# A routing search over the two 16-bit halves of the keys instead of over their 32 bits

### What is the reference?

```python
logits = x @ Wr + br
top_vals, top_idx = jax.lax.top_k(logits, TOPK)
w = jax.nn.softmax(top_vals, axis=-1)
...
key_mat = jnp.where(flat_idx[None, :] == jnp.arange(E)[:, None], w_flat[None, :], NEG)
kv, ki = jax.lax.top_k(key_mat, cap)
valid = kv > NEG / 2
tok = flat_tok[ki]
gate = jnp.where(valid, w_flat[ki], 0.0)
xe = x[tok]
...
```

### Which lines change?

The key is mapped to a whole number of the same order (for negative ones the lower 31 bits are flipped) and split into a signed upper half and a lower half of 16 bits, both held as float32. Eight rounds of two bits search the upper half; eight more search the lower one, over values in which keys with another upper half lie outside the range. The lower half is scaled by 2 to the -16, so it lies in 0 to 1. The counts are stored as bf16 (they are at most 128), and the product takes the bf16 matrix that was there for other use. The next three candidates come as one sum each over four parts: the old candidate plus a constant, made while the product runs, and a step for each of the three sums that reaches 320. The number of search rounds is 16 as before. The side work keeps its order relative to TensorE's products.

```diff
+UNASSIGNED_HIGH = float((int.from_bytes(struct.pack(">f", UNASSIGNED), "big") ^ 0x7fffffff) - 2 ** 32 >> 16)
...
+        HALF_ROUNDS = 8
+        steps = [[4.0 ** (7 - n) * unit for n in range(HALF_ROUNDS)] + [0.0] for unit in (1.0, 2.0 ** -16)]
+        lowest = (-2.0 ** 15, 0.0)
...
-        same_expert_f = sb("same_expert_f", [P, P])
...
-        digits = sb("digits", [P, 15, 3], I32)
-        candidates = sb("candidates", [P, 3], I32)
-        counts = sb("counts", [P, 3])
...
+        to_next = sb("to_next", [P, 2, HALF_ROUNDS, 3])
+        candidates = sb("candidates", [P, 2, 3])
+        parts = sb("parts", [P, 2, 3, 4])
+        counts = sb("counts", [P, 3], BF16)
...
-                const(V.tensor_scalar(same_expert_f[:], col_expert[:], pe_of, None, ALU.is_equal))
...
-                    const(V.memset(flips[:, c:c + 1], c + 1))
+                    const(V.memset(one_two_three[:, c:c + 1], c + 1.0))
...
-                for r in range(15):
-                    const(V.tensor_scalar(digits[:, r], flips[:], 2 * (14 - r), None, ALU.logical_shift_left))
+                for half in range(2):
+                    for n in range(HALF_ROUNDS):
+                        const(V.tensor_scalar(to_next[:, half, n], one_two_three[:], steps[half][n + 1] - steps[half][n], None,
+                                              ALU.mult))
...
-            V_first = (-(2.0 - 2.0 ** -23), 0.0, 2.0)
+            def search(half, keys_of):
+
+                link(V.tensor_scalar(candidates[:, 0], one_two_three[:], steps[half][0], lowest[half], ALU.mult, ALU.add))
+                for n in range(HALF_ROUNDS):
+                    r = HALF_ROUNDS * half + n
+                    now, then = n % 2, (n + 1) % 2
+                    for c in range(3):
+                        ins = V.tensor_scalar(junk[:, c], keys_of[:], candidates[:, now, c:c + 1], 0.0,
+                                              ALU.is_ge, ALU.add, accum_out=counts[:, c:c + 1])
+                    ins.then_inc(counted, 1)
+                    link(V.tensor_tensor(parts[:, now, :, 3], candidates[:, now], to_next[:, half, n], ALU.add), False)
+                    between_rounds(r - 1)
+                    dve.wait_ge(summed, r + 1)
+                    link(V.tensor_scalar(parts[:, now, :, 0:3], small[:, 0:3].unsqueeze(1).to_broadcast([P, 3, 3]),
+                                         float(CAP), steps[half][n], ALU.is_ge, ALU.mult))
+                    link(V.tensor_reduce(candidates[:, then], parts[:, now], AX.X, ALU.add))
+
             dve.wait_ge(keys_ok, 1)
-            for c in range(3):
-                ins = V.tensor_scalar(junk[:, c], keys_flat[:], V_first[c], 0.0, ALU.is_ge, ALU.add,
-                                      accum_out=counts[:, c:c + 1])
-            ins.then_inc(counted, 1)
-            dve.wait_ge(summed, 1)
-            link(V.tensor_scalar(junk3[:], small[:, 0:3], float(CAP), 0.0, ALU.is_ge, ALU.add,
-                                 accum_out=digit[:, 0:1]))
-
-            link(V.tensor_scalar(prefix[:, 0:1], digit[:, 0:1], 2.0, -1.0, ALU.is_lt, ALU.mult), False)
-            link(V.tensor_scalar(digit[:, 1:2], digit[:, 0:1], 1.0, None, ALU.is_equal), False)
-            link(V.tensor_scalar(digit[:, 2:3], digit[:, 0:1], 3.0, None, ALU.is_equal))
-            link(V.tensor_tensor(digit[:, 3:4], digit[:, 1:2], digit[:, 2:3], ALU.add))
-            link(V.tensor_scalar(flips[:, 0:1], digit[:, 3:4], 2.0 ** 30, None, ALU.mult))
-            link(V.tensor_tensor(prefix[:, 1:2], prefix[:, 0:1], flips[:, 0:1], ALU.bitwise_xor))
-            link(V.tensor_tensor(candidates[:], digits[:, 0], prefix[:, 1:2].to_broadcast([P, 3]), ALU.bitwise_xor))
-            ROUNDS = 15
-            for r in range(ROUNDS):
-                for c in range(3):
-                    ins = V.tensor_scalar(junk[:, c], keys_flat[:], candidates[:, c:c + 1].bitcast(F32), 0.0,
-                                          ALU.is_ge, ALU.add, accum_out=counts[:, c:c + 1])
-                ins.then_inc(counted, 1)
-                old, new = (r + 1) % 2, r % 2
-                if r + 1 < ROUNDS:
-                    link(V.tensor_tensor(next_prefix[:], digits[:, r + 1], prefix[:, old:old + 1].to_broadcast([P, 3]),
-                                         ALU.bitwise_xor), False)
-                between_rounds(r)
-                dve.wait_ge(summed, 2 + r)
-                link(V.tensor_scalar(junk3[:], small[:, 0:3], float(CAP), 0.0, ALU.is_ge, ALU.add,
-                                     accum_out=digit[:, 0:1]))
-                link(V.tensor_scalar(flips[:, 0:1], digit[:, 0:1], 2.0 ** (2 * (14 - r)), None, ALU.mult))
-                if r + 1 < ROUNDS:
-                    link(V.tensor_tensor(candidates[:], next_prefix[:], flips[:, 0:1].to_broadcast([P, 3]),
-                                         ALU.bitwise_xor), False)
-                link(V.tensor_tensor(prefix[:, new:new + 1], prefix[:, old:old + 1], flips[:, 0:1], ALU.bitwise_xor))
-            threshold = prefix[:, (ROUNDS - 1) % 2:(ROUNDS - 1) % 2 + 1].bitcast(F32)
-
-
-            link(V.tensor_scalar(above[:], keys_flat[:], threshold, 0.0, ALU.is_gt, ALU.add, accum_out=stats[:, 0:1]), False)
-            link(V.tensor_scalar(equal[:], keys_flat[:], threshold, 0.0, ALU.is_equal, ALU.add, accum_out=stats[:, 1:2]), False)
-            link(V.tensor_scalar(stats[:, 2:3], threshold, UNASSIGNED / 2, None, ALU.is_gt))
+            bits = keys_flat[:].bitcast(I32)
+            link(V.tensor_scalar(key_bits[:, 0], bits, 31, 1, ALU.arith_shift_right, ALU.logical_shift_right))
+            link(V.tensor_tensor(key_bits[:, 1], bits, key_bits[:, 0], ALU.bitwise_xor))
+            link(V.tensor_scalar(key_bits[:, 2], key_bits[:, 1], 16, None, ALU.arith_shift_right), False)
+            link(V.tensor_scalar(key_bits[:, 3], key_bits[:, 1], 16, 16, ALU.logical_shift_left, ALU.logical_shift_right))
+            link(V.tensor_copy(key_high[:], key_bits[:, 2]), False)
+            link(V.tensor_scalar(key_low[:], key_bits[:, 3], 2.0 ** -16, None, ALU.mult))
+            search(0, key_high)
+            link(V.tensor_copy(high_threshold[:], candidates[:, 0, 0:1]), False)
+            link(V.tensor_scalar(key_rest[:, 0], key_high[:], candidates[:, 0, 0:1], 1.0, ALU.subtract, ALU.min))
+            link(V.scalar_tensor_tensor(key_rest[:, 1], key_rest[:, 0], -1.0, key_low[:], ALU.max, ALU.add))
+            search(1, key_rest[:, 1])
+            threshold = candidates[:, 0, 0:1]
+
+
+            link(V.tensor_scalar(above[:], key_rest[:, 1], threshold, 0.0, ALU.is_gt, ALU.add, accum_out=stats[:, 0:1]), False)
+            link(V.tensor_scalar(equal[:], key_rest[:, 1], threshold, 0.0, ALU.is_equal, ALU.add, accum_out=stats[:, 1:2]), False)
+            link(V.tensor_scalar(stats[:, 2:3], high_threshold[:], UNASSIGNED_HIGH, None, ALU.is_gt))
             V.tensor_copy(stats_bf[:, 0:2], stats[:, 0:2]).then_inc(counted, 1)
-            dve.wait_ge(summed, 2 + ROUNDS)
+            dve.wait_ge(summed, 1 + 2 * HALF_ROUNDS)
...
-                mm(small[:, 0:3], same_expert_f[:], counts[:]).then_inc(summed, 1)
+                mm(small[:, 0:3], same_expert[:], counts[:]).then_inc(summed, 1)
```

More of the change, by code:

```diff
@@ L2 @@
+import struct
 from contextlib import ExitStack
@@ L155, in xattn_moe @@
         junk3 = sb("junk3", [P, 3])
-        digits = sb("digits", [P, 15, 3], I32)
-        candidates = sb("candidates", [P, 3], I32)
-        counts = sb("counts", [P, 3])
[L159 to L162, removed]
+        key_bits = sb("key_bits", [P, 4, P], I32)
+        key_high = sb("key_high", [P, P])
+        key_low = sb("key_low", [P, P])
+        key_rest = sb("key_rest", [P, 2, P])
+        one_two_three = sb("one_two_three", [P, 3])
+        to_next = sb("to_next", [P, 2, HALF_ROUNDS, 3])
+        candidates = sb("candidates", [P, 2, 3])
+        parts = sb("parts", [P, 2, 3, 4])
+        high_threshold = sb("high_threshold", [P, 1])
+        counts = sb("counts", [P, 3], BF16)
         above = sb("above", [P, P])
@@ L1039, in _ @@
             V.tensor_copy(stats_bf[:, 2:3], stats[:, 6:7]).then_inc(counted, 1)
-            dve.wait_ge(summed, 3 + ROUNDS)
+            dve.wait_ge(summed, 2 + 2 * HALF_ROUNDS)
             link(V.tensor_copy(stats[:, 7:8], small[:, 0:1]))
```

### What did one profiled run look like?

The page is one execution under the profiler, slowest core; times in us unless marked ns, Lnnn a source line. Parts: engine busy times, 40 slices in busy tenths (PEclk is TensorE's granted clock), DMA queues, the critical chain, the costliest instruction groups (busy, mean ns, idle before and its releaser), DMA issues.

```text
span 322.2 us, 5312 instructions
## 1 busy us (share of the span) xinstructions
PE 243.0 (75%) x1809; PEld 161.7 (50%) x1809; DVE 188.4 (58%) x686; ACT 67.6 (21%) x143; POOL 96.6 (30%) x152
## 2 busy tenths in 40 slices
PE   0877889989999899899996985322232486999970
PEld 0644445566556575664653644311232374686840
DVE  5445273685766965858457575477787762035052
ACT  2101513323143133250421220000000003442200
POOL 4741101055440521425106133300000046226653
PEclk9999997999999999999997696555555555999996
DMA  7240100050050320400303003300009612201230
GB/s 228 57 151 3 54 0 2 2 150 4 2 183 2 101 83 0 166 0 2 132 0 130 2 3 130 130 0 1 0 13 328 216 35 81 82 36 67 66 124 26
DMA packets 20122, 22.51 MB, mean 70 GB/s; under 512 B 3934, under 2 KB 18524, under 8 KB 20092
## 3 DMA queue, kind: packets, MB, share of 16 engines
q1 hardware_dynamic: 17564, 17.15, 16.6%
q0 software_dynamic: 1296, 3.80, 3.7%
q10 hardware_dynamic: 1232, 1.18, 1.2%
HBM read 11.25 MB, written 10.88 MB: 69 GB/s over the span
## 4 chain that ended last, share of the span: by engine, by line
PE 57%; DVE 23%; issue 7%; POOL 5%; DMA 3%; ACT 2%; SPq 1%; DVEq 0%; POOLq 0%; ACTq 0%
PE bank_a L1132 17%; PE n_ps L1132 14%; PE t_ps L1132 14%; PE bank_b L1132 10%; DVE junk L1008 4%; DVE neg_max L746 3%; DVE k_quads L735 2%; DVE recip_rows L765 2%; POOL state_table L498 2%; DMA bias_rows<-in_L_xattn_wv_bias 1%; DVE z L797 1%; POOL out L506 1%; PE bank_a L1135 1%; POOL rs_y L515 1%; DMA state_rows<-state_table,target_row 1%
## 5 line engine op out<-in xcount | busy, mean ns | idle before, releaser
L584 ACT ACTIVATE probs<-t_ps 77x512 f32<-77x512 f32 x64 | 32.7, 591 | 49.7 <-PE t_ps L1132 49.7
L409 POOL TENSOR_TENSOR rs<-mv,eps 128x2 f32<-128x2 f32 x16 | 3.8, 238 | 125.0 <-DVE mv L787 77.9
L765 DVE RECIPROCAL recip_rows<-bank_b 128x256 f32<-128x256 f32 x15 | 26.4, 1757 | 24.4 <-PE bank_b L1132 21.6
L746 DVE TENSOR_REDUCE neg_max<-n_ps 128x8 f32<-128x616 f32 x32 | 25.3, 791 | 17.8 <-PE n_ps L1132 17.8
L1132 PE MATMUL n_ps<-counts,same_expert_f 128*128 128x3 f32 x32 | 9.4, 364 | 24.4 <-DVE junk L1008 24.3
L1132 PE MATMUL n_ps<-k_quads,q_t 64*128 64x308 f32 x128 | 25.9, 481 | 0.0
L483 POOL DMA_INDIRECT xe<-z_table,source_row x6 | 6.3, 1057 | 58.9 <-DVE target_row L1077 57.7
L1132 PE MATMUL n_ps<-w_sb,probs 128*128 128x256 f32 (+1 forms) x96 | 21.4, 381 | 0.0
L1132 PEld LDWEIGHTS n_ps<-counts,same_expert_f 128*128 128x128 f32 x32 | 8.0, 311 | 26.2 <-DVE junk L1008 25.8
L1132 PE MATMUL t_ps<-xe_t,w_sb 128*128 128x320 f32 x64 | 20.1, 478 | 1.0 <-ACT b_t L649 1.0
L1132 PE MATMUL t_ps<-q_t,k_quads 32*77 32x256 f32 x256 | 19.5, 422 | 0.0
(11 more groups left out here) (252 smaller groups left out, 456.8 us busy)
## 6 DMA issues: line engine op xcount, KB each, us to landing
w_sb<-in_L_ffn_W SPq DMA_DIRECT2D x4, 1024.0 KB, 9.7
x_in<-in_x SPq DMA_DIRECT2D x8, 256.0 KB, 2.7
z_table<-z SPq DMA_DIRECT2D x8, 256.0 KB, 2.2
state_table<-z SPq DMA_DIRECT2D x8, 256.0 KB, 2.5
state_table<-x_beta SPq DMA_DIRECT2D x8, 256.0 KB, 2.8
out<-base SPq DMA_DIRECT2D x8, 256.0 KB, 3.0
state_table<-state_rows SPq DMA_DIRECT2D x1, 640.0 KB, 3.2
mask_in<-in_mask_BxSxS_ik SPq DMA_DIRECT2D x8, 77.0 KB, 3.1
```

The source lines that it names most:

```text
L409: nc.gpsimd.tensor_tensor(rs[:], mv[:, :, 1], eps[:], ALU.add).then_inc(added, 1)
L584: nc.scalar.activation(probs[0:SK, g, j].rearrange("k s q -> k (s q)"), t_ps[0:SK, j], ACT.Exp).then_inc(e_exp, 1)
L746: V.tensor_reduce(neg_max[:, t, g], n_ps[:, :, 0:J * SK].rearrange("p i (m k) -> p i m k", k=SK), AX.X, ALU.max, negate=True).then_inc(s_m ...
L765: V.reciprocal(recip_rows[:], bank[:, S:2 * S]).then_inc(s_recip, 1)
```

### How long did it take before?

| | us |
|---|---|
| median of 3 runs (lowest to highest) | 323.06 (323.01 to 323.17) |
| the profiled execution, its own time | 324.01 |
| its span in the trace | 322.2 |
| busy PE / DVE / ACT / POOL in the span | 243.0 / 188.4 / 67.6 / 96.6 |

### Faster or slower?

The edit saved 2.5% of the run time.

The changed kernel takes 314.33 us (median of 4 runs, 312.07 to 316.41) against 323.12 us (4 runs, 323.01 to 323.34): a ratio of 0.975 with a 95% interval of 0.971 to 0.980, 8.8 us less. The profiled execution took 316.41 us, its span is 314.7 us.

The account below looks back on a forecast made before the run. The search's serial chain of VectorE counts, TensorE product and VectorE decision was taken to set the end. Savings of 11.2 us less costs of 3.0 and 1.3 gave 6.9 us net, hence 316.0 us, between 314.4 and 317.9.

Parts of the forecast that it names:

- 16 shorter rounds: Search loop: one-pass bf16 product saves 0.40 us and the two-step decision 0.28 us a round, 10.9 us over 16 rounds.
- the first decision: Start of the search: the odd first decision goes too, saving some 0.3 us.
- splitting and joining the keys: Around the search: 128x128 passes, each at most 0.29 us, and two short steps cost about 3.0 us.
- side work of VectorE that the product had hidden: Between search rounds: work formerly hidden under 0.67 us now has 0.27 us, so an estimated 1.3 us is exposed.
- the two costs: In and around the search: 3.0 us for splitting and joining keys, 1.3 us for exposed VectorE side work.
- The way to slower: Expert stage: lighter TensorE search work leaves the clock low, at least 20 us more, some 337 us; slower had chance 0.02.

### Why was the prediction right in its mechanism and a little low in its size?

**What was forecast.** 316.0 us, about 7 less than before: 10.9 from 16 shorter rounds and 0.3 from the first decision, less 3.0 for splitting and joining the keys and 1.3 for side work of VectorE that the product had hidden, 6.9 in sum. Measured were 314.33 us, 8.8 less, just under the range of 314.4 to 317.9. The search itself became 8.16 us shorter (35.91 to 27.75): the gain was forecast 0.5 us too high and the two costs 1.7 us too high, and the errors partly cancel.

**The main cause is the one-pass product.** With the float32 product put back into the changed kernel, the search took 33.92 us instead of 27.75; with the bf16 product alone in the kernel before, it took 29.74 instead of 35.91. Both give 6.17 us, three quarters of the gain. VectorE cannot decide before the sums are there, so the product's time was paid in each of the 16 rounds: in a round without long side work it went from 0.67 to 0.27 us between the last count and the decision. The trace shows two matmul records for a float32 product, each of about 0.36 us and overlapping to 0.60 in the chain, and one of 0.19 us for the bf16 one, all at a granted clock of 0.50, which is 1.2 GHz. It also lists a load of the 128x128 matrix with each product, 0.50 us in float32 and 0.10 in bf16; how much of the 0.40 us is that load and how much the product itself, no run separates. The Trainium skill (FP8 and Floating Point Precision, TensorE Precision Notes) gives a true float32 product four passes; the trace shows two records per product and can't show what happens inside one.

**The new keys and the decision by sums gave 1.99 us net** (29.74 to 27.75 us in the search). The decision fell from 0.66 to 0.40 us a round. With the longer decision of the first round gone that makes 4.4 us against the kernel with the bf16 product alone (15 rounds from 1.84 us to 1.585 on average, the first from 2.18 to 1.57). Against it stand 1.49 us for the split with the first candidates and 0.91 us for the seam between the two halves of the search: more than half of what the decision gains goes to the keys.

**The rounds were sized nearly right.** 0.68 us a round was forecast; 2.22 to 1.575 is 0.65. The first round with its longer decision went from 2.58 to 1.57. Together 15 x 0.65 + 1.01 = 10.7 us, where 11.2 was forecast.

**The mis-sized terms are the two costs.** Splitting and joining took 1.49 + 0.91 = 2.4 us instead of 3.0: the shifts and conversions took 0.14 to 0.23 us each in the chain, not the 0.29 of a pass with two tensor inputs that was used as the bound. And the side work cost about 0.17 us instead of 1.3. The forecast set the pieces against the 0.27 us gap that the product leaves and estimated what would stick out. In the trace the round with a copy of 0.37 us is still 1.58 us long: the step of the decision behind a piece of side work shows 0.10 us in the chain instead of 0.18, since the step starts before the copy has ended (237.50 against 237.58 us). Only the copy of 0.60 us stuck out: its round took 1.74 us. The Trainium skill (VectorE: DVE Perf Modes, The DRAIN you can't avoid) says that the next operation starts before the flush of the one ahead is over when nothing holds it; the trace agrees, with a small sum of 0.16 us of which only 0.07 shows in the chain ahead of the next piece. Balance: 10.7 - 2.4 - 0.17 = 8.1 us against 8.16 measured.

**The medians differ by 8.8 us, the search by 8.16, and the rest is scatter.** In the traces the attention ahead of the search took 209.9 to 213.3 us and the expert part behind it 72.4 to 73.7 us, in kernels whose code there is the same. The attention differs in its first 60 us: in the shortest trace the first product starts at 6.93 us instead of the 7.58 of the kernel before, and a stretch of low clock falls at another place. With the saved time put back as idle passes of 8.17 us the kernel took 322.56 us, a ratio of 0.999 (0.995 to 1.003) to the one before. A gain of 8 us here is known to a microsecond or two by the medians; the search stage alone repeats to a hundredth (27.75, 27.74 and 27.75 us in three traces).

**The way to slower did not happen.** It was that lighter work of TensorE in the search would leave the clock low in the expert stage. The clock rose as before: 4.9 us after the first expert product in the kernel before (at 270.06 us) and 6.0 us after it in the changed one (at 261.96), which made the first 32 products 11.85 us long instead of 11.27. With float32 products that nobody reads added to bring TensorE's busy time in the search back to 11.09 us (10.81 before, 4.68 with the change), those 32 products took 11.88 us; with the float32 product put back (10.80 us busy) they took 11.92, the longest of six traces. They were shortest with the light search of the bf16 product alone (10.91 us) and of the idle passes (10.98), both with 4.68 us busy. So the load in the search is not what delays the clock, and the moment of its rise, 4.2 to 6.2 us after the first product, goes with most of what the expert part differs by: it was shortest (72.4 us) where the clock rose first. The Trainium skill (TensorE: Matmul & The Clock Gate, What's actually happening) says that the clock's activity window runs freely and that the moment of the change varies from run to run, by half a microsecond either way. These traces agree that it varies, but over 2.0 us, and no run here shows the window itself.

**What stays open** is why the opening of the attention differs between executions and puts the kernel with the bf16 product alone 3.4 us ahead in its trace, and why the first measured runs of the kernel before lay within 0.33 us of each other while later ones of it scattered by microseconds.

### What carries over to other kernels?

In a loop in which two engines wait for each other, the latency of the smallest instruction counts as often as the loop turns: there a 3-column product in float32 cost 0.4 us more than in bf16, and the counts up to 128 are exact in bf16. Try the one-line part of a redesign by itself: here it gave 6.2 of the 8.2 us in the search, while the new keys and the new decision together gave 2.0, which the medians of the whole do not show. Work placed in the shadow of a wait can cost less than its length minus the wait, since the instruction behind it overlaps with its end: here 0.60 us of work in a gap of 0.27 cost 0.17 us, and 0.37 us cost 0.01.

### What did the hardware show beyond expectation?

On VectorE a dependent small step behind an idle stretch shows 0.18 us in the chain, behind a running instruction of side work 0.04 to 0.15 us in the rounds where that work outlasts the product. The granted clock of TensorE stayed at 0.50 through the search whether TensorE was busy for 4.68 of 27.75 us or for 11.09 of 27.74 us.
